# Where the low part of an MLP's hidden tile is computed: from GpSimd to VectorE, between the attention masks

## The diff under test

The four subtractions per step leave GpSimd. VectorE does three of them after masks 0 and 1 and the fourth after mask 3; in step 16, which has no masks, it does all four after the norm of x3 (`end_h`) and ahead of the sum `hh` (`end(0)`), the statistics of it and `xm`.

```diff
@@ gpsimd, step
-                if m:
-                    for j in range(4):
-                        pool.wait_ge(s_["hth_done"], 4 * (k - 1) + j + 1)
-                        n = slice(2 * j, 2 * j + 2)
-                        nc.gpsimd.tensor_tensor(ht_l[:, n, :], ht_x[:, n, :], ht_h[:, n, :].bitcast(F32),
-                                                ALU.subtract).then_inc(s_["htl_done"], 1)
@@ vector
+            def hidden_lo(k, j):
+
+                n = slice(2 * j, 2 * j + 2)
+                dve.wait_ge(s_["hth_done"], 4 * (k - 1) + j + 1)
+                if late(k, 2):
+                    dve.wait_ge(s_["pe_w2"], k - 1)
+                nc.vector.tensor_tensor(ht_l[:, n, :], ht_x[:, n, :], ht_h[:, n, :].bitcast(F32),
+                                        ALU.subtract).then_inc(s_["htl_done"], 1)
@@ vector, step
                 if f:
                     mask(k, 0)
                     mask(k, 1)
+                if m:
+                    for j in range(3 if f else 4):
+                        hidden_lo(k, j)
...
                         if j in ENDS:
                             end(ENDS.index(j))
                         mask(k, j)
+                        if m and j == 3:
+                            hidden_lo(k, 3)
```

## The program it belongs to

```python
x = x + LN(attn_block(LN(x)))     # 16 heads of 16, causal linear attention, then an MLP 256 -> 1024 -> 256
x = x + LN(ffn_block(LN(x)))      # shared SwiGLU of 512 + the one of 8 experts that gate_w picks
# attn_block(x):
#   a = layer_norm(x) * ln1_scale + ln1_bias ; phi = relu(.) + 0.001
#   o = causal sum of phi(q) phi(k) v / causal sum of phi(q) phi(k)
#   x2 = o @ wo + x
#   x2 + gelu((layer_norm(x2) * ln2_scale + ln2_bias) @ w1 + b1) @ w2 + b2
```

## The kernel as it stood

| what | value |
|---|---|
| time, median of 3 runs | 1030.05 us (1027.92 to 1035.02) |
| profiled execution | 1034.5 us |
| its span | 1032.5 us |
| TensorE (PE) busy | 931.4 us, 90% |
| VectorE (DVE) busy | 611.4 us, 59% |
| ScalarE (ACT) busy | 319.2 us, 31% |
| GpSimd (POOL) busy | 369.3 us, 36% |
| the moved subtractions, L440 on GpSimd | 64 of them, 81.6 us, mean 1306 ns |
| chain that ended last | PE 58%, DVE 14%, POOL 11%, issue 10% |

### One profiled run, no edit

How to read it: one execution, slowest core, us unless ns; L and a number is a source line. 1 busy time by engine, 2 the same in 40 slices (tenths; PEclk the granted TensorE clock), 3 DMA queues, 4 the chain that set the end, 5 groups by cost and what they waited for, 6 DMA issues and landing times.

```text
span 1032.5 us, 19755 instructions
## 1 busy us (share of the span) xinstructions
PE 931.4 (90%) x6654; PEld 738.0 (71%) x6655; DVE 611.4 (59%) x1444; ACT 319.2 (31%) x634; POOL 369.3 (36%) x481
## 2 busy tenths in 40 slices
PE   3799998999999899999989976999999999999996
PEld 2478767777876777787677765999996655555554
DVE  5466677777677667767766536525443544554454
ACT  3143234233323423342342333435442111111110
POOL 2042332333233233323323230652003665556653
PEclk9699999999999999999999977999999999999999
DMA  6121231221213122131312114799212222222221
GB/s 173 22 42 31 83 73 31 56 59 35 67 41 71 30 54 57 33 69 41 71 21 56 49 51 163 151 199 240 65 41 87 83 90 86 83 81 81 86 82 36
DMA packets 67708, 76.72 MB, mean 74 GB/s; under 512 B 9873, under 2 KB 53586, under 8 KB 67666
## 3 DMA queue, kind: packets, MB, share of 16 engines
q1 hardware_dynamic: 59682, 55.64, 22.4%
q0 software_dynamic: 7984, 20.53, 6.9%
HBM read 45.79 MB, written 21.96 MB: 66 GB/s over the span
## 4 chain that ended last, share of the span: by engine, by line
PE 58%; DVE 14%; POOL 11%; issue 10%; ACT 4%; DMA 2%; DVEq 0%; POOLq 0%; SPq 0%; ACTq 0%
PE bank L1179 12%; PE bank L1180 11%; PE bank L1181 11%; PE bank L1203 6%; PE bank L1223 4%; PE bank L1226 4%; PE bank L1244 3%; PE bank L1486 3%; POOL x2b L485 3%; DMA x3t<-scratch_xt 2%; PE bank L1503 2%; DVE st L813 1%; POOL sx L490 1%; ACT y2t_x L574 1%; POOL hh L490 1%
## 5 line engine op out<-in xcount | busy, mean ns | idle before, releaser
L1486 PE MATMUL bank<-ew,qt 128*128 x312 | 140.6, 593 | 0.8 <-ACT qt L673 0.6
L813 DVE TENSOR_TENSOR st<-bank,cs 128x512 f32<-128x512 f32 x128 | 83.3, 683 | 37.9 <-PE bank L1203 37.9
L1179 PE MATMUL bank<-y2t_hi,w_hi 128*128 128x256 f32 x256 | 77.5, 303 | 22.0 <-DVE y2t_lo L854 22.0
L1486 PEld LDWEIGHTS bank<-ew,qt 128*128 128x128 f32 x312 | 56.3, 190 | 57.2 <-issue 57.2
L440 POOL TENSOR_TENSOR ht_lo<-ht_x,ht_hi 128x512 fp32r<-128x512 f32 x64 | 81.6, 1306 | 0.7 <-ACT ht_hi L598 0.7
L1179 PE MATMUL bank<-sx_hi,sgu_hi 128*128 128x256 f32 x256 | 75.1, 293 | 7.0 <-DVE sx_lo L972 4.9
L1503 PEld LDWEIGHTS bank<-ew,st 128*128 128x128 f32 x312 | 59.2, 190 | 25.9 <-issue 19.9
L1179 PE MATMUL bank<-w_hi,ht_hi 128*128 128x256 f32 x256 | 77.6, 303 | 0.0
L1503 PE MATMUL bank<-ew,st 128*128 x312 | 73.8, 379 | 1.5 <-DVE st L1112 1.5
L1180 PE MATMUL bank<-sx_hi,sgu_lo 128*128 128x256 f32 x256 | 74.6, 292 | 0.0
L1181 PE MATMUL bank<-sx_lo,sgu_hi 128*128 128x256 f32 x256 | 74.6, 291 | 0.0
(11 more groups left out here) (210 smaller groups left out, 2449.2 us busy)
## 6 DMA issues: line engine op xcount, KB each, us to landing
qx<-q_hl SPq DMA_DIRECT2D x128, 64.0 KB, 2.4
xin<-in_L_attn_inputs SPq DMA_DIRECT2D x16, 256.0 KB, 2.7
xr<-in_L_attn_inputs SPq DMA_DIRECT2D x16, 256.0 KB, 3.1
scratch_hy<-hh SPq DMA_DIRECT2D x16, 256.0 KB, 2.2
scratch_xn<-xm SPq DMA_DIRECT2D x16, 256.0 KB, 2.6
scratch_xt<-x3t SPq DMA_DIRECT2D x16, 256.0 KB, 3.0
x3t<-scratch_xt SPq DMA_DIRECT2D x16, 256.0 KB, 4.9
ew<-in_L_ffn_rt_gate SPq DMA_DIRECT2D x8, 512.0 KB
```

The source lines that it names most:

```text
L813: nc.vector.tensor_tensor(st[j % 4][:, :, :], (S0, S1)[j % 2][:, :].rearrange("p (h n) -> p h n", h=G), causal.rearrange("p (a n) -> p a n ...
L1179: mm(dst, a[0], b[0], start=start, stop=False)
L1486: ins = mm(bank[2 * par + a][:, :], xst[par][:, c, :], w[:, c, :], start=(c == 0), stop=(c == KC - 1))
```

## On the chip

The edit cost 4.2% of the run time.

The kernel with the change took 1074.05 us (median; 1071.02 to 1081.16) against 1032.53 us (1027.92 to 1035.95) before: a ratio of 1.0415, with a 95% interval of 1.0345 to 1.0485. It is slower by 41.5 us, about 1.8 times the 23.3 us that were forecast, and outside the range. One execution further down, of 1081.90 us in the kernel with only the loop changed, lies over 1.5% above the fastest of its kernel, and the ratio given there leaves it out.

A forecast was written before the change was run, and what follows sets the result against it. TensorE was taken to bound the kernel, pausing only for VectorE. The loop's 17.6 us, 0.6 us in step 1 and 5.1 us in step 16 made 23.3 us on 1030.05: 1053.0 us, range 1044.0 to 1060.0.

The forecast's parts named there:

- What GpSimd is freed of is off the path: Attention loop: GpSimd's copy was ready long before the second MLP product read it, so freeing GpSimd was to gain nothing.
- Three subtractions less 0.57 us of idle time make 1.26 us a step, and nothing gives it back: VectorE after mask 1: 1.83 us of work against 0.57 us idle, so masks 2 and 3 come 1.26 us later.
- The fourth after mask 3 is free: VectorE after mask 3: the fourth subtraction fits into the 1.00 us that VectorE next waits for the scores.
- xm gets faster off the path: Two xm operations on VectorE, 2.74 us against 0.73 elsewhere: no gain, as TensorE turns xm 0.5 us later without a wait.
- 0.6 us in step 1: Step 1, outside the 14 loop steps: about 0.6 us more from the subtractions on VectorE.
- Step 16: Step after the last attention step: subtractions ahead of hh delay xm, TensorE stands still, 5.1 us more.
- 14 steps x 1.26 = 17.6 us: Attention loop: TensorE's longer wait for mask 3 before its third score group, 1.26 us in each of 14 steps, 17.6 us.

## Review

### Why the prediction had the direction right and the size too small

The main cause of the measured 41.5 us is the attention loop, where three of the subtractions stand between mask 1 and mask 2 on VectorE. They make TensorE's third score wait 1.74 us for mask 3 in place of 0.58 us. That costs twice: 15.1 us by the wait itself over the 13 steps from step 2's ve_h to step 15's (the first operation on the variance of hh), and in the profiled execution 17.1 us because the granted clock of TensorE falls to 1.2 GHz in or just behind six of these waits, which makes such a step 40 us in place of 37.3. With six filler matmuls of TensorE in that wait and nothing else altered, the clock stayed at 1.00 in each of the 13 steps and the kernel took 1058.6 us in place of 1074.1, although mask 3 came just as late. The third part is step 16, with 6.2 us.

- **What GpSimd is freed of is off the path: right.** With the four subtractions on VectorE after mask 5 the loop was 1.6 us slower than before, not faster, though GpSimd was free of them.
- **Three subtractions less 0.57 us of idle time make 1.26 us a step, and nothing gives it back: right, nearly to size.** It was 1.16 us, so 16.2 us for the 14 steps of the forecast. With one subtraction ahead of mask 2 the third score waited 0.58 us as before, with two 1.14 us, with three 1.74 us.
- **The fourth after mask 3 is free: right.** Masks 4 and 5 still waited 0.41 us for the scores.
- **xm gets faster off the path: right.** It fell from 2.74 to 0.73 us and was done 2.5 us ahead of TensorE's turn of it. GpSimd's subtractions held it: in the kernel with only step 16 changed, xm still took 2.7 us in the loop, where GpSimd subtracts beside it, and 0.74 us in step 16, where it doesn't. In that loop VectorE is busy for 25.5 us a step with 61 operations, and with the four subtractions moved to it for 25.9 us with 65: four operations of 0.6 us more and 2.0 us less for xm. By the Trainium skill, SBUF — State Buffer, section "Who interferes with whom", VectorE in a two-port mode and GpSimd exclude each other for a whole instruction. The trace agrees with 2.74 against 0.73 us, while a pair of masks, which have one of their operands in PSUM, took 1.27 us beside GpSimd's subtractions and 1.28 us without.
- **0.6 us in step 1: can't be seen.** GpSimd's ve_h of step 2 starts at 105.83 us, before at 105.98 us, but the start of the kernel alone moves it from 103.0 to 111.3 us between the kernels tried.
- **Step 16: right in kind, a little low.** The wait for xm grew by 5.4 us against a forecast of 5.1, but the drain by 6.2 us. The clock was lower too, 0.68 in the stretch from step 16's ve_h to step 17's against 0.83, but that stretch took 20.1 us against 20.6, so that the 0.9 us left over are the clock's is not shown. With step 16 alone changed the kernel took 1042.2 us, 8.0 us more than before (5.3 to 10.9 by the interval).
- **The step that failed** is the sum "14 steps x 1.26 = 17.6 us". It took the matmuls after the longer wait at the speed that they had in the kernel before, where the clock was 1.00 in all of these steps. A term was missing: 6 steps of some 2.8 us each, 17.1 us in all, about as much as the forecast had for the waits. In the kernel with only the loop changed there were eight such steps, and it took 1076.4 us in spite of a step 16 as before.

The Trainium skill, TensorE: Matmul & The Clock Gate, section "What's actually happening", says that the clock passes at a rate set by how busy TensorE has recently been. By that rule a wait in the middle of TensorE's work has a second price. The trace agrees: before, 33.4 us of 36.1 us were busy and the clock was 1.00; after, it fell to 0.50 in the wait of 1.74 us that ended at 413.56 us and stayed there until after 419 us.

What stays open is which of the waits loses the clock: six or eight of 13 equal waits did, in runs of consecutive steps (three, five without, three in the change; five, five without, three with only the loop changed), and none of those of 1.14 us. The traces show one regularity. In the last three long steps of the change the clock fell 0.4 us before the end of the wait, then 0.6 us and then 1.2 us behind it, and at the next wait it held; with only the loop changed the last three read 0.3 us before, 0.6 and 1.4 us behind. So the moment of the fall moves against the wait from step to step, and each of the four runs of long steps in these two executions ended with a fall 1.2 to 1.4 us behind the wait. What sets that moment no run here tells.

### What to carry to other kernels

An engine with idle time on average can have none where work is put: read from the timeline how long it idles at that place, and take the price of what exceeds it (here 0.57 us held one subtraction of 0.61 us, the other two went on the path in full, and the same four were nearly free after mask 5). When a change makes TensorE wait longer in a dense stretch, price the matmuls behind the wait at the lower clock too and widen the range upwards, as the number of such steps isn't fixed by the program; compare TensorE's busy time and the granted clock step by step before looking for another cause. Read the drain of a pipeline as a case of its own, as its order of waits isn't that of the loop.

### What the runs showed of the hardware that was not expected

- A wait of 1.74 us within a step with 33.4 us of matmuls took TensorE from 2.4 to 1.2 GHz, in six and in eight of 13 such steps. Only three of these 14 falls came in the wait itself; the others came 0.3 to 1.7 us behind it, with TensorE at work again. Waits of 1.14 us at the same place took it down in none of 13, and a wait of 1.60 us for y2t_lo elsewhere in each step, before as after, left the steps of before at 1.00.
- More matmuls made the kernel faster: six fillers in each step, and 1058.6 us in place of 1074.1 us.
- Four subtractions of VectorE (2.49 us) nearly fit into the 2.0 us that xm lost to GpSimd's own four (5.08 us): the 13 steps took 472.6 us against 471.0 us.
